# Attention's rows of maxima: turned by VectorE in blocks of 32 and put in order through DRAM, with a lead of 24 products

## The chip, the cores and the metric

The kernel runs on one core of a Trainium2 chip. The metric is the device time of one execution in microseconds (us); the time of a kernel is the median of its runs.

## What is computed

The program is a block of two layers on one sequence of 2048 tokens of width 512. The first layer adds causal attention with a linear position bias (16 heads of 32) and a choice between two experts; the second adds a linear attention with decay and a gated feed-forward part with ternary weights. Only the first attention is touched, and the rounding of the first expert's weights, which runs beside it.

```python
qkv = x @ Wqkv + bqkv
q, k, v = heads(q), heads(k), heads(v)          # 16 heads, 2048 tokens, 32 wide
scores = jnp.einsum('bhid,bhjd->bhij', q, k) * scale
scores = scores + alibi_causal_bias(s, NUM_HEADS)
attn = jax.nn.softmax(scores, axis=-1)          # subtracts each row's maximum
out = jnp.einsum('bhij,bhjd->bhid', attn, v)
return out.transpose(0, 2, 1, 3).reshape(b, s, 512) @ Wo + bo
```

## The kernel before

The stages follow one another: normalisation and the projections to q, k and v, then the attention (about 168 to 892 us of the profile), then the output projection, the experts, the linear attention and the ternary part. All of the change lies in `attention_stage`.

**Pairs, chunks, steps.** Heads are taken in 8 pairs p, the queries of a pair in 4 chunks c of 512, so there are 32 chunks n = 4p + c. Chunk c has 4, 8, 12 or 16 steps of 128 keys each (`kt`), 40 steps g in a pair and 320 in all. In a step TensorE multiplies keys by queries into `att_scores` (`score`, L853, and L856 on the diagonal), ScalarE takes the exponential of it into `att_probs` (L935), and two steps later TensorE multiplies that by the values into `att_outp` (`sums`, L870). A score waits for the exponential two steps before it.

**The maxima.** Softmax has to subtract each query's maximum before the exponential. The maximum is put into the product itself: the query operand `qs` has two more rows (SROWS on), which hold the negated maximum in two parts, one rounded and the rest. So the maxima of a chunk must be known before its first score. They come from a first pass over the same products, with the queries on the partitions: for each of 320 units (t, g) a pair of products (`unit_product`, L822, with L825 on the diagonal; one for each head h) goes into one of two banks `att_unit`, and VectorE reduces each to a column of `att_maxes` (`take`, L953). This pass runs LEAD = 22 units ahead of the steps: in step g TensorE does score(g), the first product of unit g + 22, sums(g - 2), and the second product. Before step 0 there are 22 units by themselves.

**Turning a chunk's maxima.** When the last unit of a chunk is reduced, VectorE makes `negmax` (L962), its rounded part (L963) and the rest (L964), three small operations one behind the other. The result stands with the queries on the partitions and has to lie along a row. TURN_AFTER = 2 units later TensorE transposes the tile `turned` against an identity into the first bank of `att_unit` (L832), VectorE copies 16 rows of 128 out of it (L971), and ScalarE issues four DMAs (L918) that write these rows into the two rows of the query operand, four pieces of 512 B each. The first score of the chunk waits for them (`row_in`). The first product of the unit at hand stands behind sums(g - 2) in such a step, as the bank is taken.

**What else runs there.** ScalarE copies each chunk's sums out (L909) and rounds the first expert's weights in 16 pieces (`ws.hi`, L145, of a stage tile `att_wstage` that POOL loads), in every second step from g = 25 on. POOL loads those weights, makes their low parts, and quantises the ternary weights; its loads and stores are DMAs of its own queue. SyncE loads a pair's operands: the first three chunks' queries of pair p + 2 when score(40p + 24) is issued, and, when sums(40p - 1) is done, the last chunk's queries, the keys and the values of pair p + 1 (the values in pieces of 256 B), with the stores of the chunks between. Operand tiles are borrowed from buffers of the experts, so the queries are named `moew_wal`, `moew_wbl`, `route_wah` and the like in the rows.

Queues in the profile: q1 holds SyncE's DMAs, q0 POOL's, q10 ScalarE's.

## Time and profile before

| | |
|---|---|
| runs | 1853.96, 1854.16, 1855.44 us (median 1854.16) |
| the profiled execution | 1851.68 us, its span 1850.0 us |
| mean granted TensorE clock | 0.947 of full speed |
| TensorE (PE) busy | 1670.8 us, 90% of the span |
| VectorE (DVE) busy | 939.7 us, 51% |
| ScalarE (ACT) busy | 590.2 us, 32% |
| GpSimd (POOL) busy | 648.4 us, 35% |

The page lists costly groups of instructions with their busy time and with the idle time in front of them on their engine, and names what ended that idle time (the releaser). An idle engine costs nothing unless it is the one that the others wait for. A timeline row gives the start, the duration, and in brackets the idle time before it and its releaser; one row may join several instructions (x2). ACTq, SPq and POOLq rows are the time that an engine spends on issuing DMAs. The clock column PEclk is the share of full speed granted to TensorE.

### The profile page before, as it was taken

The page shows a single profiled execution, that of the slowest core. Times are in us where ns is not written, and L with a number is a line of the kernel's source. Part 1 is how long each engine was busy: PE and PEld are TensorE (multiplying, and loading weights), DVE is VectorE, ACT ScalarE, POOL GpSimd, SP SyncE. Part 2 cuts the span into 40 slices and gives each one's busy share as a digit, 9 for nine tenths or more (in the row PEclk, how much of TensorE's full clock was granted, in tenths as well). Part 3 has the DMA queues.
Part 4 walks back from the last instruction along what each step waited for, and adds up shares of the span by engine and source line. Part 5 has one row for each costly group of instructions (what it writes and reads, how often), then busy time and mean ns, then how long its engine had stood idle before and what let it go on. Part 6 is the DMA issues. An engine that isn't in the chain of part 4 may idle for free. (4 is left out here: it accounts for less than half of the span.)

```text
span 1850.0 us, 22875 instructions
## 1 busy us (share of the span) xinstructions
PE 1670.8 (90%) x8402; PEld 1095.5 (59%) x8402; DVE 939.7 (51%) x1572; ACT 590.2 (32%) x809; POOL 648.4 (35%) x530
## 2 busy tenths in 40 slices
PE   5998999999999999999697999939999993699997
PEld 4885444444444444443476777727777772488886
DVE  7764665566656566663243555534654553122222
ACT  3210254444444444445221212244323321122221
POOL 4000323758777886600235666623110110000000
PEclk9997699999999999999798999969999996799999
DMA  6877235343525353500462121134030211701210
GB/s 232 272 231 191 31 85 114 92 96 111 136 71 130 109 106 81 133 10 6 142 233 91 52 69 53 56 132 154 20 115 1 92 47 57 267 21 71 91 45 23
DMA packets 97302, 188.28 MB, mean 102 GB/s; under 512 B 26779, under 2 KB 36395, under 8 KB 95323
## 3 DMA queue, kind: packets, MB, share of 16 engines
q1 hardware_dynamic: 72206, 119.66, 22.8%
q0 software_dynamic: 13648, 51.61, 9.3%
q10 hardware_dynamic: 11344, 15.63, 2.7%
q8 instruction: 65, 1.06, 0.3%
q14 instruction: 39, 0.31, 0.1%
HBM read 121.71 MB, written 64.90 MB: 101 GB/s over the span
## 5 line engine op out<-in xcount | busy, mean ns | idle before, releaser
L953 DVE TENSOR_REDUCE att_maxes<-att_unit 128x1 f32<-128x512 f32 (+3 forms) x640 | 385.4, 611 | 253.3 <-PE att_unit L822 150.7
L935 ACT ACTIVATE att_probs<-att_scores 128x1024 f32<-128x1024 f32 (+1 forms) x320 | 285.5, 895 | 375.0 <-PE att_scores L853 184.0
L870 PE MATMUL att_outp<-att_probs,att_vs 128*64 128x512 f32 (+3 forms) x1280 | 307.3, 559 | 0.0
L822 PE MATMUL att_unit<-route_wbh,route_wah 100*128 100x512 f32 (+2 forms) x320 | 149.3, 483 | 12.0 <-PEq L57 6.4
L1487 PE MATMUL glu_u<-glu_xh,glu_w 128*128 128x512 f32 x352 | 139.4, 396 | 18.7 <-DMA glu_xl<-zn_lo 18.7
L822 PE MATMUL att_unit<-moew_wbl,moew_wal 100*128 100x512 f32 (+2 forms) x320 | 139.7, 444 | 0.7
L1488 PE MATMUL glu_u<-glu_xl,glu_w 128*128 128x512 f32 x352 | 139.1, 395 | 0.0
L822 PEld LDWEIGHTS att_unit<-route_wbh,route_wah 100*128 100x128 f32 x320 | 65.6, 208 | 121.5 <-DVE att_maxes L953 82.4
L822 PEld LDWEIGHTS att_unit<-moew_wbl,moew_wal 100*128 100x128 f32 x320 | 60.8, 192 | 118.8 <-DVE att_maxes L953 82.2
L1546 DVE TENSOR_TENSOR glu_hid<-glu_sig,glu_u 128x512 f32<-128x512 f32 x44 | 30.2, 687 | 169.1 <-ACT glu_sig L1526 169.1
L1560 POOL DMA_DIRECT2D out<-glu_y x4 | 3.2, 790 | 311.8 <-DVE glu_y L1551 251.2
L853 PE MATMUL att_scores<-moew_wal,moew_wbl 102*128 102x512 f32 (+2 forms) x320 | 107.6, 408 | 3.1 <-ACT att_probs L935 3.1
L853 PE MATMUL att_scores<-route_wah,route_wbh 102*128 102x512 f32 (+2 forms) x320 | 106.8, 406 | 0.0
L870 PEld LDWEIGHTS att_outp<-att_probs,att_vs 128*64 128x64 f32 x1280 | 63.9, 136 | 69.4 <-issue 56.0
L2086 POOL TENSOR_TENSOR lin_sig<-lin_o_copy,lin_sig 128x512 f32<-128x512 f32 x16 | 20.4, 1273 | 218.1 <-ACT lin_o_copy L1955 218.1
L1487 PEld LDWEIGHTS glu_u<-glu_xh,glu_w 128*128 128x128 f32 x352 | 67.5, 192 | 33.5 <-issue 19.1
L1497 PE MATMUL glu_down<-glu_w,glu_hh 128*128 128x512 f32 x176 | 70.2, 399 | 15.2 <-DVE glu_hl L1539 15.2
L1398 POOL TENSOR_SCALAR moe_r<-moe_z,route_f 128x512 f32<-128x512 f32 x34 | 69.1, 2033 | 25.5 <-DVE moe_z L1332 24.8
L1488 PEld LDWEIGHTS glu_u<-glu_xl,glu_w 128*128 128x128 f32 x352 | 67.4, 192 | 14.1
L1526 ACT ACTIVATE glu_sig<-glu_u 128x512 f32<-128x512 f32 x44 | 26.3, 598 | 148.2 <-PE glu_u L1488 148.2
L853 PEld LDWEIGHTS att_scores<-moew_wal,moew_wbl 102*128 102x128 f32 x320 | 59.7, 197 | 21.7 <-issue 12.5
L1498 PE MATMUL glu_down<-glu_w,glu_hl 128*128 128x512 f32 x176 | 69.6, 396 | 0.0
(276 smaller groups left out, 3417.1 us busy)
## 6 DMA issues: line engine op xcount, KB each, us to landing
att_q_raw<-in_w POOLq DMA_DIRECT2D x48, 352.0 KB, 3.9
w_ternary<-att_q_out POOLq DMA_DIRECT2D x24, 352.0 KB, 2.6
glu_w<-w_ternary ACTq DMA_DIRECT2D x9, 768.0 KB, 11.9
xn<-qkv_x SPq DMA_DIRECT2D x4, 1024.0 KB, 7.9
q_hi<-qkv_hi SPq DMA_DIRECT2D x16, 256.0 KB, 3.3
q_lo<-qkv_lo SPq DMA_DIRECT2D x16, 256.0 KB, 4.3
k_hi<-qkv_hi SPq DMA_DIRECT2D x16, 256.0 KB, 2.9
k_lo<-qkv_lo SPq DMA_DIRECT2D x16, 256.0 KB, 3.7
```

The source lines that it names most:

```text
L822: last = pe.matmul(unit[:, h, 0:cover], qs[par][0:SROWS, h, t * P:(t + 1) * P], ks[par][0:SROWS, h, g * CH:g * CH + cover], start=True, st ...
L853: last = pe.matmul(scores[:, g % 2, h, start:CH], ks[par][:, h, kt * P:(kt + 1) * P], qs[par][:, h, c * CH + start:(c + 1) * CH], start=Tr ...
L870: last = pe.matmul(outp[v_cols(h), c % 2, off:CH], vs[p % 2][:, kt, v_cols(h)], probs[:, g % 4, h, off:CH], start=kt == 0, stop=kt == TT * ...
L935: act.activation(probs[:, g % 4, :, off:CH], scores[:, g % 2, :, off:CH], ACT.Exp).then_inc(exped, 1)
L953: dve.tensor_reduce(maxes[:, h, t, g:g + 1], unit[:, h, 0:width], AX.X, ALU.max).then_inc(unit_taken, 1)
L1398: pool.tensor_scalar(r[:, half, :], z[:, half, :], 0.0, rt.f1[:, j:j + 1], ALU.max, ALU.mult).then_inc(relued, 1)
L1487: pe.matmul(u[:, n % 2, :], w[:, k, s], xh[par][:, k, :], start=k == 0, stop=False)
L1488: last = pe.matmul(u[:, n % 2, :], w[:, k, s], xl[par][:, k, :], start=False, stop=k == KT - 1)
L1497: pe.matmul(down[:, t, :], hh[:, n % 2, s], w3[:, f, :], start=f == 0, stop=False)
L1498: last = pe.matmul(down[:, t, :], hl[:, n % 2, s], w3[:, f, :], start=False, stop=f == GT - 1)
L1526: act.activation(sig[:, n % 2, :], u1[:, n % 2, :], ACT.Sigmoid).then_inc(sig_ready, 1)
L1546: dve.tensor_tensor(hid[:, n % 2, :], sig[:, n % 2, :], u2[:, n % 2, :], ALU.mult).then_inc(hid_ready, 1)
```

## The change

- LEAD goes from 22 to 24: two more units stand before step 0, and the first pass is two units further ahead.
- The transpose on TensorE and the copy on VectorE are gone, and with them the order in which the first product stands behind the sums. VectorE transposes the tile `turned` itself, in blocks of 32 x 32, as a fourth small operation. The columns of `turned` are laid out otherwise, so that each block turned is a block of a row.
- The four small operations stand behind one reduction each: behind the two reductions of the unit after the chunk's last, and the two of the next. Before, the three stood together behind the last unit.
- The blocks are not in the order of a row. ScalarE stores them with four DMAs (`store_rows`, L888 of the changed kernel, 16 pieces of 128 B each) into a DRAM tensor `maxima`, and two steps later, when all four have landed, fetches the chunk's two rows with one DMA (`fetch_rows`, L894). The waits stand on ScalarE's queue, ahead of the exponentials that follow.
- The first expert's rounding (L145) takes every third step from g = 25 on, to g = 70, and not every second, to g = 55.

SyncE's and POOL's code is as before.

The diff, shortened where nothing changes:

```diff
 NS = len(MAIN)
...
 CHUNK_END = [sum(TT * (b + 1) for b in range(c + 1)) for c in range(NCH)]
-LEAD, TURN_AFTER = 22, 2
+LEAD, STORE_AFTER, FETCH_AFTER = 24, 4, 6
         pool.wait_ge(self.idx_in, 16)
-def attention_stage(nc, early, aq_d, ak_d, qh_d, ql_d, kh_d, kl_d, v_d, att_d, sum_d, rt, route_d, w, ahead, ternary):
+def attention_stage(nc, early, aq_d, ak_d, qh_d, ql_d, kh_d, kl_d, v_d, rows_d, att_d, sum_d, rt, route_d, w, ahead, ternary):
         maxes = st.sb("maxes", [P, 2, QT, NCH])
...
         turned = st.sb("turned", [P, P])
-        split = turned[:, 0:2 * 2 * TT].rearrange("p (a h t) -> p a h t", a=2, h=2)
-        rows = [st.sb(f"rows{i}", [2 * 2 * TT, P], F32R) for i in range(2)]
+        split = turned[:].rearrange("p (t a h) -> p a h t", t=TT, h=2)[:, 0:2]
+        rows = [st.sb(f"rows{i}", [P, TT, HD]) for i in range(2)]
         att = st.sb("att", [P, 2, CH])
...
         pair_in = [st.sem(f"pair_in{i}") for i in range(2)]
-        v_in, row_in = ([st.sem(f"{n}{i}") for i in range(2)] for n in ("v_in", "row_in"))
+        v_in, row_in, rows_stored = ([st.sem(f"{n}{i}") for i in range(2)] for n in ("v_in", "row_in", "rows_stored"))
         unit_made, unit_taken = st.sem("unit_made"), st.sem("unit_taken")
-        max_step, rows_made, rows_ready = st.sem("max_step"), st.sem("rows_made"), st.sem("rows_ready")
+        max_step, rows_ready = st.sem("max_step"), st.sem("rows_ready")
         scored, exped, summed = st.sem("scored"), st.sem("exped"), st.sem("summed")
...
         MAX_LINKS = 3
-        SPLIT_FROM = 25
+        SPLIT_FROM, SPLIT_EVERY = 25, 3
         NG, NN = NPAIR * NS, NPAIR * NCH
...
             return slice(h * 2 * HD, (h + 1) * 2 * HD)
-        def turns_before(v):
-            done = [n for n in range(NN) if last_unit_of(n) + TURN_AFTER <= v]
-            return done, [n for n in done if last_unit_of(n) + TURN_AFTER == v]
         def load_values(eng, p):
...
                 last.then_inc(unit_made, 1)
-            def turn(n, v):
-                pe.wait_ge(max_step, (n + 1) * MAX_LINKS)
-                if v:
...
             def score(g):
...
                 if kt == 0:
-                    pe.wait_ge(row_in[n % 2], (n // 2 + 1) * 64)
+                    pe.wait_ge(row_in[n % 2], (n // 2 + 1) * 16)
                 if g % NS == 0:
...
                     router.ranks(pe)
-                _, now = turns_before(v)
-                for n in now:
-                    turn(n, v)
...
                 for h in range(2):
...
                 v = g + LEAD
-                now = turns_before(v)[1]
                 score(g)
-                for n in now:
-                    turn(n, v)
-                if v < NG and not now:
+                if v < NG:
                     unit_product(v, 0)
...
                 if v < NG:
-                    if now:
-                        turned_before(v)
-                        unit_product(v, 0)
                     unit_product(v, 1)
...
                 act.activation(att[:, c % 2, :], outp[:, c % 2, :], ACT.Copy).then_inc(copied, 1)
-            def max_rows(n):
+            def store_rows(n):
+                act.wait_ge(rows_ready, n + 1)
+                for r in range(2 * 2):
+                    act.dma_start(rows_d[n, r, :].rearrange("(t b q) -> b t q", t=TT, q=HD), rows[n % 2][r:P:HD, :, :]
+                                  ).then_inc(rows_stored[n % 2], 16)
+            def fetch_rows(n):
                 p, c = divmod(n, NCH)
-                act.wait_ge(rows_ready, n + 1)
-                for part in range(2):
-                    for h in range(2):
...
+                act.wait_ge(rows_stored[n % 2], (n // 2 + 1) * 64)
+                act.dma_start(qs[p % 2][SROWS:SROWS + 2, :, c * CH:(c + 1) * CH].bitcast(F32),
+                              rows_d[n].rearrange("(a h) q -> a h q", h=2)).then_inc(row_in[n % 2], 16)
+            def chunks_at(g, later):
+                return [n for n in range(NN) if max(last_unit_of(n) + later - LEAD, -1) == g]
+            def move_rows(g):
+                for n in chunks_at(g, STORE_AFTER):
+                    store_rows(n)
+                for n in chunks_at(g, FETCH_AFTER):
+                    fetch_rows(n)
             router.load(act)
             load_values(act, 0)
-            for n in rows_at(-1):
-                max_rows(n)
+            move_rows(-1)
             for g in range(NG):
...
                     copy_out((g - 3) // NS, MAIN[(g - 3) % NS][0])
-                for n in rows_at(g):
-                    max_rows(n)
-                if g >= SPLIT_FROM and g % 2 and (g - SPLIT_FROM) // 2 < len(ahead):
...
+                move_rows(g)
+                piece, between = divmod(g - SPLIT_FROM, SPLIT_EVERY)
+                if g >= SPLIT_FROM and not between and piece < len(ahead):
+                    ws.hi(act, piece)
             copy_out(NPAIR - 1, NCH - 1)
...
         def _(dve):
-            def take(v):
+            def take(v, h):
                 t, g = UNITS[v % NS]
                 width, _ = unit_span(t, g)
-                for h in range(2):
-                    dve.wait_ge(unit_made, 2 * v + h + 1)
-                    dve.tensor_reduce(maxes[:, h, t, g:g + 1], unit[:, h, 0:width], AX.X, ALU.max).then_inc(unit_taken, 1)
...
+                dve.wait_ge(unit_made, 2 * v + h + 1)
+                dve.tensor_reduce(maxes[:, h, t, g:g + 1], unit[:, h, 0:width], AX.X, ALU.max).then_inc(unit_taken, 1)
+            def finish_max(n, link):
                 c = n % NCH
-                dve.wait_ge(unit_taken, 2 * (last_unit_of(n) + 1))
-                if n:
-                    dve.wait_ge(rows_made, n)
...
+                if link == 0:
+                    dve.wait_ge(unit_taken, 2 * (last_unit_of(n) + 1))
+                    if n:
+                        dve.wait_ge(rows_ready, n)
+                    ins = dve.tensor_reduce(negmax[:], maxes[:, :, c * TT:(c + 1) * TT, 0:c + 1], AX.X, ALU.max, negate=True)
+                else:
+                    dve.wait_ge(max_step, n * MAX_LINKS + link)
+                if link == 1:
+                    ins = dve.tensor_copy(split[:, 0].bitcast(F32R), negmax[:])
+                if link == 2:
+                    ins = dve.tensor_tensor(split[:, 1].bitcast(F32R), negmax[:], split[:, 0], ALU.subtract)
+                if link == 3:
+                    if n >= 2:
+                        dve.wait_ge(rows_stored[n % 2], n // 2 * 64)
+                    dve.transpose(rows[n % 2][:].rearrange("p t q -> p (t q)"), turned[:]).then_inc(rows_ready, 1)
+                else:
+                    ins.then_inc(max_step, 1)
             router.count(dve)
             dve.wait_ge(turned_set, 1)
-            for v in range(NG + TURN_AFTER):
+            link_at = {2 * last_unit_of(n) + 2 + link: (n, link) for n in range(NN) for link in range(MAX_LINKS + 1)}
+            for v in range(NG + 2):
                 if v == LEAD:
                     router.places(dve)
-                for n in turns_before(v)[1]:
-                    take_rows(n)
-                if v < NG:
...
+                for h in range(2):
+                    if v < NG:
+                        take(v, h)
+                    if 2 * v + h in link_at:
+                        finish_max(*link_at[2 * v + h])
         @block.gpsimd
...
             w = ExpertWeights(wst, early, (i["W0a"], i["W1a"]), (i["W0b"], i["W1b"]), i["L0_Wo"])
-            attention_stage(nc, early, aq_d, ak_d, qh_d, ql_d, kh_d, kl_d, v_d, att_d, sum_d,
+            attention_stage(nc, early, aq_d, ak_d, qh_d, ql_d, kh_d, kl_d, v_d, dram("maxima", [NPAIR * NCH, 4, CH]), att_d, sum_d,
                             rt, (i["route_cst"], i["route_ids"], i["route_dump"], idx_d), w, w.first, ternary)
...
                 xg = [xst.sb(f"xg{n}", [P, D]) for n in range(2)]
```

VectorE, the end of the second chunk of a later pair. `att_maxes<-att_unit` is the reduction of a product, `att_negmax` and `att_turned` the small operations, `att_rows` the turned maxima. Before:

```order
L953 TENSOR_REDUCE att_maxes<-att_unit 128x1 x8
L962 TENSOR_REDUCE att_negmax<-att_maxes 128x8
L963 CAST att_turned<-att_negmax 128x8
L964 TENSOR_TENSOR att_turned<-att_negmax,att_turned 128x8
L953 TENSOR_REDUCE att_maxes<-att_unit 128x1 x2
L971 CAST att_rows<-att_unit 16x128
```

After:

```order
L933 TENSOR_REDUCE att_maxes<-att_unit 128x1 x9
L942 TENSOR_REDUCE att_negmax<-att_maxes 128x8
L933 TENSOR_REDUCE att_maxes<-att_unit 128x1
L946 CAST att_turned<-att_negmax 128x2x4
L933 TENSOR_REDUCE att_maxes<-att_unit 128x1
L948 TENSOR_TENSOR att_turned<-att_negmax,att_turned 128x2x4
L933 TENSOR_REDUCE att_maxes<-att_unit 128x1
L952 STREAM_TRANSPOSE att_rows<-att_turned 128x128
```

The small operations move from one cluster to four places, each behind a reduction, and the copy gives way to the transpose.

TensorE, a step in which a chunk's maxima are turned before, in the first pair. `att_scores` are the scores, `att_unit` the first pass, `att_outp` the sums, and L832 the transpose. Before:

```order
L822 MATMUL att_unit<-moew_wbl,moew_wal 128x512
L853 MATMUL att_scores<-route_wah,route_wbh 128x256
L856 MATMUL att_scores<-route_neg_k,route_ident 128x128
L853 MATMUL att_scores<-route_wah,route_wbh 128x256
L856 MATMUL att_scores<-route_neg_k,route_ident 128x128
L832 MATMUL att_unit<-route_cst,att_turned 128x128
L870 MATMUL att_outp<-att_probs,att_vs 64x384 x2
L822 MATMUL att_unit<-moew_wbl,moew_wal 128x256
```

After:

```order
L817 MATMUL att_unit<-moew_wbl,moew_wal 128x512
L837 MATMUL att_scores<-route_wah,route_wbh 128x256
L840 MATMUL att_scores<-route_neg_k,route_ident 128x128
L837 MATMUL att_scores<-route_wah,route_wbh 128x256
L840 MATMUL att_scores<-route_neg_k,route_ident 128x128
L817 MATMUL att_unit<-moew_wbl,moew_wal 128x256
L820 MATMUL att_unit<-route_neg_q,route_ident 128x128
L854 MATMUL att_outp<-att_probs,att_vs 64x384 x2
```

The transpose is gone, and the unit's first product stands ahead of the sums, as in every other step; it belongs to a unit two further on.

ScalarE, the start of the third chunk of the second pair. L935 (L916) is the exponential, L909 (L883) the copy of a chunk's sums, L145 the rounding. Before:

```order
L145 ACTIVATE route_wbh<-att_wstage 128x512
L935 ACTIVATE att_probs<-att_scores 128x2x256
L909 ACTIVATE att_att<-att_outp 128x512
L935 ACTIVATE att_probs<-att_scores 128x2x128
L145 ACTIVATE route_wbh<-att_wstage 128x512
L935 ACTIVATE att_probs<-att_scores 128x1024
L918 DMA moew_wal<-att_rows 1x4x128 x4
L935 ACTIVATE att_probs<-att_scores 128x1024
L145 ACTIVATE route_wbh<-att_wstage 128x512
```

After:

```order
L883 ACTIVATE att_att<-att_outp 128x512
L916 ACTIVATE att_probs<-att_scores 128x2x128
L888 DMA maxima<-att_rows 4x4x32 x4
L145 ACTIVATE route_wbh<-att_wstage 128x512
L916 ACTIVATE att_probs<-att_scores 128x1024 x2
L894 DMA moew_wal<-maxima 2x2x512
L916 ACTIVATE att_probs<-att_scores 128x1024
L883 ACTIVATE att_att<-att_outp 128x512
L145 ACTIVATE route_wbh<-att_wstage 128x512
```

The four DMAs stand one exponential earlier and write to DRAM, and the one that reads it back stands two exponentials behind them.

## Rows read from the trace of the kernel before

**Rows 1.** Timeline of ACT, a full step and one without units.
```profile
510.59 1.02 ACT L935 ACTIVATE att_probs<-att_scores 128x1024 f32<-128x1024 f32 x1 [1.13 <-PE att_scores L853]
...
871.22 1.02 ACT L935 ACTIVATE att_probs<-att_scores 128x1024 f32<-128x1024 f32 x1 [0.65 <-PE att_scores L853]
```

**Rows 2.** Waits, 216 to 889 us: in total, times, the longest.
```profile
PEld att_unit L832 <- DVE att_turned L964: 9.2, 8, 2.0
...
PE att_unit L832 <- DVE att_maxes L953: 6.8, 9, 1.6
```

**Rows 3.** Timeline of PE in a step that turns: start, duration, work, idle before.
```profile
711.25 0.64 PE L853 MATMUL att_scores<-moew_wal,moew_wbl 102*128 102x512 f32 x2
711.72 0.27 PE L832 MATMUL att_unit<-route_cst,att_turned 128*128 128x128 f32 x1
711.92 1.08 PE L870 MATMUL att_outp<-att_probs,att_vs 128*64 128x512 f32 x4
...
713.51 0.63 PE L853 MATMUL att_scores<-moew_wal,moew_wbl 102*128 102x512 f32 x2
714.22 0.38 PE L822 MATMUL att_unit<-route_wbh,route_wah 100*128 100x256 f32 x1
```

**Rows 4.** The page's costliest group: busy us, mean ns, idle before.
```profile
L953 DVE TENSOR_REDUCE att_maxes<-att_unit 128x1 f32<-128x512 f32 (+3 forms) x640 | 385.4, 611 | 253.3 <-PE att_unit L822 150.7
```

**Rows 5.** Timeline of PE ahead of step 0, units alone.
```profile
190.64 0.45 PE L832 MATMUL att_unit<-route_cst,att_turned 128*128 128x128 f32 x1 [0.63 <-DVE att_maxes L953]
191.46 1.22 PE L822 MATMUL att_unit<-route_wbh,route_wah 100*128 100x512 f32 x2 [0.37 <-DVE att_rows L971]
...
195.71 1.40 PE L822 MATMUL att_unit<-route_wbh,route_wah 100*128 100x512 f32 x2 [0.18 <-DVE att_maxes L953]
```

**Rows 6.** Timeline of ACT around a wait for a weight piece.
```profile
309.66 1.02 ACT L935 ACTIVATE att_probs<-att_scores 128x1024 f32<-128x1024 f32 x1 [0.21 <-PE att_scores L853]
317.37 0.63 ACT L145 ACTIVATE route_wbh<-att_wstage 128x512 fp32r<-128x512 f32 x1 [6.68 <-DMA att_wstage<-in_W0b]
...
330.00 1.02 ACT L935 ACTIVATE att_probs<-att_scores 128x1024 f32<-128x1024 f32 x1 [1.25 <-PE att_scores L853]
```

**Rows 7.** Busy times (PE, PEld, DVE, ACT, POOL), PEclk, DMA share, GB/s.
```profile
318.00:329.00 11.00, 10.04 (x28) 4.29 (x28) 3.46 (x5) 4.65 (x7) 5.41 (x6) 0.53 0.52 129
```

**Rows 8.** Timeline of ACT, the same seven exponentials in a later pair.
```profile
575.53 1.02 ACT L935 ACTIVATE att_probs<-att_scores 128x1024 f32<-128x1024 f32 x1 [0.62 <-PE att_scores L853]
...
588.17 1.02 ACT L935 ACTIVATE att_probs<-att_scores 128x1024 f32<-128x1024 f32 x1 [0.70 <-PE att_scores L853]
```

**Rows 9.** Timelines of ACT and PE while the first queries are loaded.
```profile
610.48 0.38 ACT L935 ACTIVATE att_probs<-att_scores 128x256 f32<-128x256 f32 x1 [1.58 <-PE att_scores L856]
...
619.35 0.48 PE L853 MATMUL att_scores<-route_wah,route_wbh 102*128 102x512 f32 x1
...
695.70 0.38 ACT L935 ACTIVATE att_probs<-att_scores 128x256 f32<-128x256 f32 x1 [1.58 <-PE att_scores L856]
```

**Rows 10.** ScalarE's DMA queue, 619.2 to 620.9 us: packets, MB, share.
```profile
q10 hardware_dynamic: 32, 0.01, 3.6%
```

**Rows 11.** ScalarE's DMA queue, 702.4 to 703.3 us: packets, MB, share.
```profile
q10 hardware_dynamic: 32, 0.01, 10.2%
```

**Rows 12.** Timelines of ACT and PE while keys are loaded.
```profile
567.81 0.38 ACT L935 ACTIVATE att_probs<-att_scores 128x256 f32<-128x256 f32 x1 [1.09 <-PE att_scores L856]
569.86 2.42 ACTq L918 DMA_DIRECT2D route_wah<-att_rows  x4
...
577.01 0.40 PE L853 MATMUL att_scores<-route_wah,route_wbh 102*128 102x512 f32 x1
```

**Rows 13.** ScalarE's DMA queue, 572.8 to 580.3 us.
```profile
q10 hardware_dynamic: 32, 0.01, 0.8%
```

**Rows 14.** DMAs of line 231, four bytes a partition, to DRAM.
```profile
DMA to landing us min/median/max: 7.6/12.0/12.8
```

**Rows 15.** The page's DMA issues: count, KB each, us to landing.
```profile
w_ternary<-att_q_out POOLq DMA_DIRECT2D x24, 352.0 KB, 2.6
```

More of the change, by code:

```diff
@@ L826, in unit_product @@
                 last.then_inc(unit_made, 1)
-            def turn(n, v):
-                pe.wait_ge(max_step, (n + 1) * MAX_LINKS)
-                if v:
-                    pe.wait_ge(unit_taken, 2 * min(v, NG) - 1)
-                pe.transpose(unit[:, 0, 0:P], turned[:], cst[:, 0, :]).then_inc(rows_made, 1)
-            def turned_before(v):
-                done, now = turns_before(v)
-                if now:
-                    pe.wait_ge(rows_ready, len(done))
             def score(g):
@@ L894, in _ @@
                 if v < NG:
-                    if now:
-                        turned_before(v)
-                        unit_product(v, 0)
                     unit_product(v, 1)
@@ L937, in _ @@
                     copy_out((g - 3) // NS, MAIN[(g - 3) % NS][0])
-                for n in rows_at(g):
-                    max_rows(n)
-                if g >= SPLIT_FROM and g % 2 and (g - SPLIT_FROM) // 2 < len(ahead):
-                    ws.hi(act, (g - SPLIT_FROM) // 2)
+                move_rows(g)
+                piece, between = divmod(g - SPLIT_FROM, SPLIT_EVERY)
+                if g >= SPLIT_FROM and not between and piece < len(ahead):
+                    ws.hi(act, piece)
             copy_out(NPAIR - 1, NCH - 1)
@@ L965, in finish_max @@
-                assert chain.n == MAX_LINKS
-            def take_rows(n):
-                dve.wait_ge(rows_made, n + 1)
-                if n >= 2:
-                    dve.wait_ge(row_in[n % 2], n // 2 * 64)
-                dve.tensor_copy(rows[n % 2][:], unit[0:2 * 2 * TT, 0, 0:P]).then_inc(rows_ready, 1)
+                if link == 0:
[5 more added lines that the diff above has]
+                    dve.wait_ge(max_step, n * MAX_LINKS + link)
@@ L973, in _ @@
             router.count(dve)
             dve.wait_ge(turned_set, 1)
-            for v in range(NG + TURN_AFTER):
+            link_at = {2 * last_unit_of(n) + 2 + link: (n, link) for n in range(NN) for link in range(MAX_LINKS + 1)}
+            for v in range(NG + 2):
                 if v == LEAD:
                     router.places(dve)
-                for n in turns_before(v)[1]:
-                    take_rows(n)
-                if v < NG:
-                    take(v)
-                for n in range(NN):
-                    if last_unit_of(n) == v:
-                        finish_max(n)
+                for h in range(2):
[3 more added lines that the diff above has]
+                        finish_max(*link_at[2 * v + h])
```

11 lines of the change are left out of this document (removed).

## The prediction, written before the changed kernel ran

> **What bounds the kernel now.** I read four views in this order. The timeline of ScalarE first: in the attention stage a full step takes 2.15 us, of which the exponential is 1.02 and 1.13 are spent waiting for the scores; a step that has no units any more takes 1.67 [rows 1]. So TensorE sets the pace, and what leaves its stream leaves the time. Then the waits of the stage, to see where TensorE itself waits; the largest that the change touches are at the transpose L832 [rows 2]. Then TensorE's timeline in one step that turns [rows 3], and last ScalarE's timeline with its DMA queue at the places where the rows of maxima move, since the change puts a wait in there.
>
> All sums are made against the profiled execution, 1851.68 us, which is 2.48 below the median of the runs; I add that back at the end.
>
> **Gains, part by part.**
>
> *The transpose in the loop.* A step that turns lasts from 711.25 to 713.51, 2.26 us against 2.15: 0.11 more, for 0.20 of transpose less what it overlaps. In the step behind it the first product begins 0.71 after the score and not 0.47, as its bank was given back late: 0.24 [rows 3]. I found the second part at about two of four turns, so 0.11 + 0.12 = 0.23 a turn. Of 32 turns 30 stand in the loop: 6.9 us.
>
> *The waits at L832.* The weight load and the product of the transpose wait 9.2 and 6.8 us, 17 times [rows 2]. A weight load's wait lies in part beside the product ahead of it, and without the transpose the unit's own product may wait for its reduction. I count half as path, 8.5, and let 2 come back: 6.5 (bounds 0 and 16).
>
> *What VectorE does instead.* Its small operations now stand behind one reduction each. A reduction takes 0.61 in the mean [rows 4], so two leave 0.93 of a full step free, 0.46 behind each; the three old operations have 8 elements a partition and fit. The transpose of 128 x 128 is in no row. It writes a quarter of what a reduction reads; between nothing and 0.61 I take 0.2, near the quarter, which fits as well. Cost nothing; if cover fails, a whole 0.61 less 0.46 is 0.15 in each of 32 chunks, 5 us.
>
> *Ahead of step 0.* Two turns there wait 0.63 and 0.37 and not the 0.18 of a plain unit [rows 5]: 0.82 each, 1.6 us.
>
> *The rounding.* At 310.68 ScalarE comes to a weight piece that has not landed and waits 6.68 us for it [rows 6]. The exponentials behind it go on late, TensorE idles, and from 318 to 329 its granted clock is 0.53, near the 1.2 GHz level [rows 7]. From the first exponential to the seventh it takes 20.34 us [rows 6]; the same seven take 12.64 in a later pair [rows 8]. With a piece every third step this piece comes due at step 58 and not 47, behind the burst of loads. The burst then falls on the piece of step 49, three earlier in the list. The stage tile has two buffers, so a load is issued when the piece two before it is rounded: it has six steps, 12.9 us, to land, not four, 8.6. The late one needed 8.6 + 6.7 = 15.3, so the next would be some 2.4 late. ScalarE has 1.13 to spare in a step and TensorE runs two scores ahead of the exponential; I take that to hide it, and the low clock to go with the wait. The gain is 7.7 us (bounds 0 and 7.7).
>
> Sum of gains: 6.9 + 6.5 + 1.6 + 7.7 = 22.7.
>
> **Costs.**
>
> *The lead.* Two units more by themselves take 1.40 + 0.18 = 1.58 each [rows 5], and two steps at the end lose theirs, 2.15 - 1.67 = 0.48 each [rows 1]: 3.2 - 1.0 = 2.2 us.
>
> *The way through DRAM.* The four stores are issued behind one exponential, the fetch behind the second next. Behind the waiting fetch stand on ScalarE's queue the exponential after it, the copy of a chunk's sums and the next exponentials, and TensorE's score two steps on waits for that exponential. So a store that lands late stops TensorE, where before the rows had until the chunk's first score. The limit, from the exponential before the stores: the score at 619.35 must not move, so the exponential starts by 618.33 and the fetch, 0.6 to issue (2.42 for four [rows 12]), by 617.7, which is 7.2 us behind 610.48 [rows 9]. The chunks outside the bursts (n odd, and the even ones that no load meets) I count at nothing: the limit leaves 5.0 us between the last store's issue, at about +2.2, and its landing.
>
> In 12 chunks the stores meet SyncE's loads. Six meet the queries (n divisible by 4). The rows of before moved there from 619.2 to 620.9 [rows 10], through 10.4 us behind the exponential; in the next pair by 703.3 [rows 11], 7.6 behind 695.70 [rows 9]. Mean 9.0 against 7.2: 1.8 x 6 = 10.8 us. They waited behind data that was issued ahead of them, so that the stores go out 2 us earlier helps little.
>
> Six meet the keys and values (n = 4p + 2). There the limit is 577.01 - 1.02 - 0.6 = 575.4, 7.6 behind 567.81 [rows 12], and all pieces moved between +5.0 and +12.5 [rows 13], issued from +2.05 on. Issued at +0.4, they should move some 2 us earlier, so that pieces land about +3 to +10.5, and the last of the stores later than the mean, at about +8.4: 0.8 x 6 = 5.0 us (bounds 0 and 2.9 x 6 = 17). The fetch then queues behind the values; I count on its being there for the chunk's first score, five steps on.
>
> A store of 128 B pieces to DRAM is in no row. The nearest from below is one of 352 KB, 2.6 us to landing [rows 15]; from above pieces of 4 bytes a partition, 7.6 to 12.8 [rows 14]. Under 5 us costs nothing in a calm chunk. A piece of 128 B is nearer to the first by what it carries, so I add nothing beyond the queueing.
>
> Sum of costs: 2.2 + 10.8 + 5.0 = 18.0. Balance -4.7: 1851.68 - 4.7 = 1847.0, and with 2.48 to the median **1849.5**.
>
> **Rivals.**
>
> *The stores overtake the loads.* That the old rows stood still for 6 to 8 us speaks against it, but these went into SBUF and had no one waiting at once, and in the key burst they trickled through beside the loads [rows 13]. If each queue gets its turn, no store is late, and the 15.8 us of the two bursts fall away: 1849.5 - 15.8 = 1833.7. The Trainium skill ("DMA: Bandwidth & Descriptors", Queues, rings and completion order) says that an engine goes round the queues for which it has work; by that rule the time is this 1834. The trace agrees for the keys and disagrees for the queries, where nothing of ScalarE's queue moved until 619.2. Chance 0.20.
>
> *Small stores land late in the bursts (slower).* 64 pieces a chunk go to DRAM, each with its own write. The three stores of 4-byte pieces took at least 7.6 and the large ones 2.6 [rows 14, 15], 5.0 more; if half of that, 2.5, comes on top in the 12 burst chunks, where there is no room left, the cost is 30 us: 1849.5 + 30 = 1879.5. It decides from 0.4 us a burst chunk on (4.7 / 12), which is little. For it: the rows at line 231. Against it: those fell in busy stretches too, and a calm chunk has 5 us to spare. The Trainium skill (the same page, Specifications) says that below 512 B the DMA engines read, modify and write; no row here shows that for 128 B. Chance 0.28.
>
> *The rounding's gain does not come.* If the wait only moves to another piece, or the clock falls elsewhere, 7.7 is lost: 1857.2. For it: the burst of loads is still there, and a late fetch idles TensorE in the same way. Chance 0.10.
>
> *The change does not do what it says* would mean that TensorE's waits for the maxima stay, as VectorE's operations push the reductions back; that is the 5 us above and lies in the forecast's own range.
>
> **How the numbers follow.** The forecast's case has 0.42, with its own range 1843 to 1856 (term by term: the waits at L832 and the key burst move it by some 6). A difference of 0.2%, 3.7 us, is about what a measurement of this kernel can tell. So faster means below 1850.5: from the forecast's case 0.24, all of the overtaking, 0.20, together 0.44. Within 0.2%, up to 1857.9: 0.15 of the forecast's case and 0.03 of the lost rounding, 0.18. Slower: 0.28, 0.07 and 0.03, 0.38. The range reaches from the overtaking, 1834, to 1876, which leaves out the upper half of the late stores.
>
> **What would show it.** Right: no transpose on TensorE; steps of 2.15 where chunks used to turn; no wait of ScalarE for `att_wstage` over 1 us; a full clock from 318 to 329; and six waits of ScalarE's fetch of about 1.8 and six of 0.8 us. Stores that land within 4 us in the query bursts show the overtaking; fetch waits of 3 us and more, with exponentials late behind them, the late stores. The forecast is wrong altogether if the stores are late in calm chunks too, since that multiplies by 31, or if the fetch comes behind the values and TensorE's wait at a chunk's first score is what grows.

## The result and the profile after

The changed kernel takes 1880.0 us in the median (1868.95 to 1888.8, 4 runs) against 1854.8. The two medians stand as 1.014 to 1; the ratio on record, from all runs, is 1.0105, with a 95% interval from 1.0061 to 1.015. It is slower by 1%, and 1880 lies above the range (1834 to 1876). Two kernels below had one execution far off all others, 3928 us in e6_cluster and 8847 us in e8_split2, and the ratios go by the rest. Its profiled execution took 1873.8 us, 22.1 more than the one of before. The last operation of ScalarE in the attention tells where most of that came about: 889.63 before; below the changed kernel, and e2_no_dram, in which nothing on ScalarE waits for a store.

```profile
906.37 0.60 ACT L883 ACTIVATE att_att<-att_outp 128x512 f32<-128x512 f32 x1 [1.07 <-PE att_outp L854]
```

```profile
870.52 0.60 ACT L883 ACTIVATE att_att<-att_outp 128x512 f32<-128x512 f32 x1 [1.07 <-PE att_outp L854]
```

So within the attention the change gains 19.1 us where the stores hold nobody up, and loses 35.9 where they do: 16.7 net. The other 5.4 of the 22.1 come later, in stages that the change doesn't touch.

The waits of the attention stage in the changed kernel, 216 to 906 us (total, times, longest):

```profile
ACT att_probs L916 <- DMA maxima<-att_rows: 44.2, 9, 9.3
ACT route_wah L145 <- DMA maxima<-att_rows: 5.7, 1, 5.7
ACT route_wbh L145 <- DMA att_wstage<-in_W0b: 2.9, 1, 2.9
```

No row of L832 is left [rows 2], and the wait for a weight piece fell from 6.7 to 2.9. In their place ScalarE waits for its stores. At the worst one, the first chunk of the fourth pair, ScalarE's timeline reads:

```profile
443.80 0.38 ACT L916 ACTIVATE att_probs<-att_scores 128x256 f32<-128x256 f32 x1 [1.58 <-PE att_scores L840]
443.81 2.23 ACTq L888 DMA_DIRECT2D maxima<-att_rows  x4
446.14 1.03 ACT L916 ACTIVATE att_probs<-att_scores 128x1024 f32<-128x1024 f32 x1 [1.96 <-PE att_scores L837]
447.46 1.02 ACT L916 ACTIVATE att_probs<-att_scores 128x1024 f32<-128x1024 f32 x1 [0.29 <-PE att_scores L837]
457.02 0.64 ACTq L894 DMA_DIRECT2D moew_wal<-maxima  x1
457.76 1.02 ACT L916 ACTIVATE att_probs<-att_scores 128x1024 f32<-128x1024 f32 x1 [9.28 <-DMA maxima<-att_rows]
```

The fetch goes out 13.2 us behind the exponential ahead of the stores. TensorE does the rest of its queue and then stands (its timeline), and from 456 to 465 us its granted clock is 0.62, a mean over both levels: from 457.4 to 464.0 it is 0.50, the 1.2 GHz level (PEclk, third from the end, in the rows of windows):

```profile
458.83 1.22 PE L837 MATMUL att_scores<-route_wah,route_wbh 102*128 102x512 f32 x2 [5.85 <-ACT att_probs L916]
```

```profile
456.00:465.00 9.00, 6.17 (x15) 2.49 (x15) 2.55 (x6) 4.35 (x5) 7.19 (x14) 0.62 0.07 16
...
457.40:464.00 6.60, 5.17 (x11) 2.29 (x11) 1.62 (x4) 3.36 (x4) 5.77 (x12) 0.50 0.09 22
```

The DMA queues of the changed kernel: from 443.8 to 450 only SyncE's queue moves; from 450 to 455.7 ScalarE's 80 packets go through beside it, and none after; the fetch is issued 1.3 us behind that end. The last row is a calm chunk, 468.3 to 471.4, where all 80 are through in 3 us.

```profile
q1 hardware_dynamic: 44, 0.27, 86.9%
...
q1 hardware_dynamic: 208, 0.96, 75.1%
q10 hardware_dynamic: 80, 0.01, 1.8%
...
q10 hardware_dynamic: 80, 0.01, 1.9%
```

This burst is not a plain one, though. In the first row SyncE's 44 packets take 86.9% of 16 engines for 6.2 us, 2.0 us each; in the second, 208 packets take 0.33 us each. POOL had sent its store of line 231, four bytes a partition to DRAM [rows 14], 4.8 us ahead of the load, and SyncE's packets are slow until about when it has landed (POOL's timeline). The same stands in this pair's burst in e1_late_fetch, e5_both_late, e6_cluster and e10_cluster_late, where POOL's store goes out 0.6 to 1.1 us ahead and the load's packets at first take over 3.0 us each; in the other bursts of these kernels they take 0.4:

```profile
438.99 0.57 POOL L231 DMA_DIRECT2D w_sums<-att_q_below  x1 [0.29 <-POOL att_q_below L200]
448.23 0.55 POOL L233 DMA_DIRECT2D att_q_total<-w_sums  x1 [8.66 <-DMA w_sums<-att_q_below]
```

Over the six chunks that meet the queries, the last piece of a store moved 7.6 to 11.8 us behind the exponential (mean 8.96), and the fetch was issued at 9.66, 10.60, 13.22, 9.97, 11.55 and 9.20 (mean 10.7).

### The profile page after: what moved, and what is told of

It reads as the page before. It is cut to its first block and busy times, and to the rows that moved or that the text cites. A ratio compares the mean times of both kernels' runs of the same rounds, so it can differ in the third digit from the quotient of the medians.

```text
span 1872.1 us, 22749 instructions
## 1 busy us (share of the span) xinstructions
PE 1675.6 (90%) x8370; PEld 1096.5 (59%) x8370; DVE 940.9 (50%) x1572; ACT 589.0 (31%) x809; POOL 648.4 (35%) x530
## 3 DMA queue, kind: packets, MB, share of 16 engines
q1 hardware_dynamic: 72206, 119.66, 22.7%
## 5 line engine op out<-in xcount | busy, mean ns | idle before, releaser
L933 DVE TENSOR_REDUCE att_maxes<-att_unit 128x1 f32<-128x512 f32 (+3 forms) x640 | 391.8, 615 | 271.6 <-PE att_unit L817 166.5
L916 ACT ACTIVATE att_probs<-att_scores 128x1024 f32<-128x1024 f32 (+1 forms) x320 | 285.5, 896 | 387.1 <-PE att_scores L840 171.3
L817 PE MATMUL att_unit<-route_wbh,route_wah 100*128 100x512 f32 (+2 forms) x320 | 154.0, 491 | 11.0 <-PEq L57 6.4
L837 PEld LDWEIGHTS att_scores<-route_wah,route_wbh 102*128 102x128 f32 x320 | 61.6, 204 | 21.7 <-ACT att_probs L916 19.1
```

Of the source, the lines that this page charges most:

```text
L817: last = pe.matmul(unit[:, h, 0:cover], qs[par][0:SROWS, h, t * P:(t + 1) * P], ks[par][0:SROWS, h, g * CH:g * CH + cover], start=True, st ...
L837: last = pe.matmul(scores[:, g % 2, h, start:CH], ks[par][:, h, kt * P:(kt + 1) * P], qs[par][:, h, c * CH + start:(c + 1) * CH], start=Tr ...
L916: act.activation(probs[:, g % 4, :, off:CH], scores[:, g % 2, :, off:CH], ACT.Exp).then_inc(exped, 1)
L933: dve.tensor_reduce(maxes[:, h, t, g:g + 1], unit[:, h, 0:width], AX.X, ALU.max).then_inc(unit_taken, 1)
```

## Experiments

Two theories. **W**: the loss is ScalarE's wait for stores that queue beside SyncE's loads. **S**: it is the rest of the change (the lead, the spread operations, TensorE's new order). All ratios are against runs of the kernel before on the same chip; its median there was 1858 to 1862 us and its runs spread from 1845 to 1878, so the times are read by their ratios.

**e1_late_fetch**

```diff
                 for n in chunks_at(g, FETCH_AFTER):
-                    fetch_rows(n)
+                    if n % NCH:
+                        fetch_rows(n)
+                for n in chunks_at(g, FETCH_AFTER + 8):
+                    if n % NCH == 0:
+                        fetch_rows(n)
```

> The changed kernel, but the fetch of each pair's first chunk (n divisible by 4) stands 10 steps behind its stores and not 2, still 7 steps ahead of the chunk's first score. Theory W (ScalarE's wait for the stores beside the load of the queries is the loss): in the changed kernel's trace the fetch is issued 9.7, 10.6, 13.2, 10.0, 11.6 and 9.2 us behind the exponential ahead of the stores, where 7.1 costs nothing, 21.6 us in all, and TensorE's granted clock falls behind four of the six stalls, some 6 us more. With no wait there both go: about 27 us off the changed kernel, 1853 from the median 1880, 1846 from its profiled execution. Rival S (the small operations behind each pass, the lead of 24 and the new order on TensorE cost time): the time stays above 1870, and ScalarE's waits only move.

1840.75 us (1836 to 1850, 10 runs), ratio 0.9901 [0.9864, 0.9937]. W holds, and more came back than the 27 us it named: its profiled execution is 34.0 us under the changed kernel's. S falls: all of its parts are in this kernel, which beats the kernel before by 1%.

**e2_no_dram**

```diff
-                    act.dma_start(rows_d[n, r, :].rearrange("(t b q) -> b t q", t=TT, q=HD), rows[n % 2][r:P:HD, :, :]
-                                  ).then_inc(rows_stored[n % 2], 16)
...
+                    dst = qs[p % 2][SROWS + r // 2:SROWS + r // 2 + 1, r % 2, c * CH:(c + 1) * CH].bitcast(F32)
+                    act.dma_start(dst.rearrange("a (b x) -> a b x", x=P), rows[n % 2][r:P:HD, :, :].rearrange("b t q -> b (t q)")
+                                  ).then_inc(row_in[n % 2], 16)
...
-                for n in chunks_at(g, FETCH_AFTER):
-                    fetch_rows(n)
```

`fetch_rows` is gone, and the waits on `rows_stored` are on `row_in`. What this kernel leaves out is the order: a chunk's maxima do not stand in the order of its queries.

> The changed kernel without the way through DRAM: four DMAs write VectorE's turned blocks straight into the operand's rows, in four pieces of 512 B each as in the kernel before, and nothing on ScalarE waits for them. The maxima then stand in another order within a chunk than the queries (the part that is left out), which changes no count or size of work. Theory W: all waits of ScalarE for stores are gone, those beside the keys too (some 3 us), and 31 fetches are not issued: 2 to 5 us under e1_late_fetch, about 1849, and with the gains as predicted it may reach 1834. Rival S: above 1870.

1835.3 us (1834 to 1839, 4 runs), ratio 0.9872 [0.9817, 0.9927]. This is what the gains are worth by themselves; the prediction had 20.5 (22.7 less 2.2 for the lead), the attention gained 19.1. Against this kernel the changed one loses, chunk by chunk, 28.6 us in the six bursts of queries, 4.1 in three chunks beside keys and values, and 4.7 where the first pair's third chunk has its stores, beside no load of SyncE at all; the rest differs by 1.6 the other way.

**e3_before_split3**: the kernel before with the rounding in every third step.

```diff
-                if g >= SPLIT_FROM and g % 2 and (g - SPLIT_FROM) // 2 < len(ahead):
-                    ws.hi(act, (g - SPLIT_FROM) // 2)
+                piece, between = divmod(g - SPLIT_FROM, SPLIT_EVERY)
+                if g >= SPLIT_FROM and not between and piece < len(ahead):
+                    ws.hi(act, piece)
```

> The kernel before with one part of the change alone: the first expert's rounding in every third step. If the gain of 7.7 us that the prediction put on it is real, 1854.8 becomes 1847. The rival: the wait for a weight piece or the low clock only moves elsewhere, and the time stays within 3.7 us of 1854.8.

1850.5 us, ratio 0.9946 [0.9908, 0.9985]: about 10 us faster, with 7.7 inside the interval. The second pair took 84.6 us and not 92.9. ScalarE still waits for a piece:

```profile
318.31 0.63 ACT L145 ACTIVATE route_wbh<-att_wstage 128x512 fp32r<-128x512 f32 x1 [3.72 <-DMA att_wstage<-in_W0b]
```

That is the 2.4 that the prediction had as late and hidden, 3.7 and nearly hidden; no low clock follows it. In this profile the sixth pair takes 7.8 us more than in the kernel before, with a granted clock of 0.51 from 644.5 to 654.7 us, so its attention is only 3.3 us shorter. Why the clock fell there is open.

**e4_late_queries**: the changed kernel, the loads moved and not the fetch.

```diff
-                    sp.wait_ge(scored, p * NS + NS - QT)
+                    sp.wait_ge(scored, p * NS + NS - QT + 5)
```

> The changed kernel, but SyncE loads the queries of the pair after next five steps later, behind the point where the stores have landed. Theory W says that the stores are late because they queue beside this load: without it they land as in a calm chunk (last piece 3.0 us behind the exponential), the six stalls and the clock's falls go, and the time is that of e1_late_fetch within 4 us. Rival Q (stores of 128 B pieces to DRAM are slow in landing by themselves): the stalls stay, and the time stays above 1870. If the later load comes too late for the next pair's first pass, TensorE would wait there and the time would rise again.

1849.7 us (1839 to 1867), ratio 0.992 [0.9882, 0.9957]. Rival Q falls: in five of the six chunks the same stores of 128 B pieces now land at once. But the time is 9 us over e1_late_fetch, where W named 4 at most. ScalarE's timeline where the queries used to load:

```profile
525.57 2.22 ACTq L888 DMA_DIRECT2D maxima<-att_rows  x4
527.89 1.02 ACT L916 ACTIVATE att_probs<-att_scores 128x1024 f32<-128x1024 f32 x1 [1.94 <-PE att_scores L837]
529.23 1.02 ACT L916 ACTIVATE att_probs<-att_scores 128x1024 f32<-128x1024 f32 x1 [0.31 <-PE att_scores L837]
529.23 0.64 ACTq L894 DMA_DIRECT2D route_wah<-maxima  x1
```

Five of the six fetches went out within 4.0 us, one at 7.6, with its pieces through at 3.0 and POOL's store of line 231 out since 1.1 us ahead of it. The profiled execution is 10 us over e1_late_fetch, since a chunk beside the keys had its stores late this time: fetch at 15.4 us, 10 us lost there. SyncE had begun that load 1.1 us ahead of the stores; in e1_late_fetch it began 0.3 us behind them. That opened the next question, why the stores beside the keys are sometimes late.

**e5_both_late**, and again as **e12_both_late_again**: e1_late_fetch, and also the fetch beside the keys two steps later.

```diff
                 for n in chunks_at(g, FETCH_AFTER):
-                    if n % NCH:
+                    if n % 2:
                         fetch_rows(n)
+                for n in chunks_at(g, FETCH_AFTER + 2):
+                    if n % NCH == 2:
+                        fetch_rows(n)
```

> As e1_late_fetch, and the fetch of the chunks that meet the keys and values (n = 4p + 2) stands four steps behind its stores and not two. In e1_late_fetch the third chunk's fetch waits until 9.4 us behind the exponential, 2.3 too long, and its second chunk takes 3.5 us more than before; of the six in the loop none waits beyond 7.1 in that profile, but in e4_late_queries one did, until 15.4, and cost 10. Theory W: the 3.5 us go, 1837 against 1840.8 for e1_late_fetch, and the spread of the runs (1836 to 1850) gets narrower, towards that of e2_no_dram (1834 to 1839). Rival: a fetch so late comes behind the values, the chunk's first score waits on TensorE, and the time is 1841 or more.

1839.0 us (1836 to 1840, 4 runs), ratio 0.9877 [0.9817, 0.9937]; the 3.5 us in the first pair came back.

> e5_both_late once more, so that the three others have it on their own chip: 1836 to 1841, and its interval against the kernel before gets narrower.

1835.2 us (1830 to 1840, 10 runs), ratio 0.9871 [0.9839, 0.9903]. The rival shows only as a trace: the first score waits for a fetch once, 1.1 us. This profile's first pair takes longer than e5_both_late's, 4.4 us of it in its second chunk. The stores aren't the reason: ScalarE waits for none of them there. From 215 to 228 us the granted clock is 0.50, where it was 1.00 in e5_both_late: the low clock at the start of the stage lasted longer.

**e6_cluster**: e1_late_fetch, the four small operations in one place.

```diff
-            link_at = {2 * last_unit_of(n) + 2 + link: (n, link) for n in range(NN) for link in range(MAX_LINKS + 1)}
+            links_at = {2 * last_unit_of(n) + 3: n for n in range(NN)}
...
-                    if 2 * v + h in link_at:
-                        finish_max(*link_at[2 * v + h])
+                    if 2 * v + h in links_at:
+                        for link in range(MAX_LINKS + 1):
+                            finish_max(links_at[2 * v + h], link)
```

> As e1_late_fetch, but VectorE's four small operations stand in one cluster, behind the second reduction of the unit after the chunk's last. The prediction took 2 us of waits to remain with one operation behind each pass. If the spreading is worth something, the cluster makes a product of TensorE wait in each of 30 chunks: 0.2 to 0.3 us each, 6 to 9 in all, 1847 to 1850. If the gain is the transpose's leaving TensorE alone, it stays at 1841 within 3.

1874.7 us (1857 to 1885 but for the one), ratio 1.0053 [1.0011, 1.0095], 34 us over e1_late_fetch by the medians and 28 by the ratios, and neither guess was right. The profiled execution took 1885.5 us, 11 over the median. In it most chunks outside the loads agree with e1_late_fetch within 0.2 us; four beside the keys had their fetch at 11.5 to 14.9 us. VectorE's timeline in this kernel shows why:

```profile
477.52 0.17 DVE L946 TENSOR_REDUCE att_negmax<-att_maxes 128x8 f32<-128x24 f32 x1
477.73 1.57 DVE L950 CAST att_turned<-att_negmax 128x8 fp32r<-128x8 f32 x1
```

and TensorE's, waiting for the reduction behind it:

```profile
480.48 0.51 PE L817 MATMUL att_unit<-moew_wbl,moew_wal 100*128 100x512 f32 x1 [1.53 <-DVE att_maxes L937]
```

The exponential ahead of the stores comes 1.7 us later in this chunk, but the loads, which SyncE issues on sums that are done already, do not. So the loads now stand ahead of the stores (issues of SyncE and ScalarE, e6_cluster; the chunk of that row):

```profile
481.61 0.32 SPq L369 DMA_DIRECT2D route_wah<-q_hi  x1
...
482.91 2.29 ACTq L888 DMA_DIRECT2D maxima<-att_rows  x4
...
485.42 0.59 SPq L763 DMA_DIRECT2D att_vs<-v  x1
497.81 0.64 ACTq L894 DMA_DIRECT2D moew_wal<-maxima  x1
```

In e1_late_fetch the same chunk has them the other way round, and the fetch is issued 6.8 us behind the stores' first issue and not 14.9:

```profile
472.00 2.29 ACTq L888 DMA_DIRECT2D maxima<-att_rows  x4
472.29 0.32 SPq L369 DMA_DIRECT2D route_wah<-q_hi  x1
...
476.81 0.38 SPq L763 DMA_DIRECT2D att_vs<-v  x1
478.81 0.64 ACTq L894 DMA_DIRECT2D moew_wal<-maxima  x1
```

**e7_lead22**: e1_late_fetch with `LEAD, STORE_AFTER, FETCH_AFTER = 22, 4, 6`.

> As e1_late_fetch with the lead of the kernel before, 22. By the prediction two units more ahead cost 2.2 us: 1838.5. The rival: the lead also keeps stores and fetches out of each other's way, the fourth chunk's fetch comes in the last step before its first score, TensorE waits there in eight pairs, and the time is 1843 or more. The unchanged stages behind the attention, 5.7 us longer in e1_late_fetch than before, would tell whether the lead has to do with that.

1944.3 us, ratio 1.045 [1.0384, 1.0517]: far from the forecast 1838.5 and beyond what its rival named, so this run puts no price on the lead. The stores beside the keys are now issued when nearly all of the load is, 3.4 to 5.3 us behind its first, and their fetches go out 11.3 to 14.8 us behind the exponential. ScalarE's longest waits and TensorE's for the fetched rows, 216 to 970 us:

```profile
ACT att_probs L920 <- DMA maxima<-att_rows: 53.1, 6, 10.4
PEld att_scores L837 <- DMA route_wah<-maxima: 17.2, 4, 9.5
```

**e8_split2** and **e11_split2_late**: e1_late_fetch and e5_both_late with `SPLIT_EVERY = 2`.

> As e1_late_fetch with the first expert's rounding in every second step again. The wait for a weight piece (6.7 us) and the low clock behind it come back: 7.7 us, 1848.5. The rival: in the shifted program the piece has landed by then, and the time stays at 1841.

1855.6 us, ratio 0.9978 [0.9937, 1.0019], 15 us over e1_late_fetch and not 7.7. In the profile 6.9 us of it stand where the weight piece is waited for, and 10 more in two chunks beside keys with late stores (fetches at 8.5 and 12.1 us).

> e5_both_late with the rounding in every second step: the price of that part alone, with no late stores over it. e8_split2 lost 6.9 us in pair 1, where the weight piece is waited for, and 10 more beside late stores. The prediction's 7.7: 1847. Less than 3 us would mean that the wait is not what costs.

1844.1 us (1836 to 1852), ratio 0.9908 [0.9874, 0.9943], 8.9 over its twin e12_both_late_again. The wait is back, and the second pair takes 6.2 us more than in the twin:

```profile
322.29 0.63 ACT L145 ACTIVATE route_wbh<-att_wstage 128x512 fp32r<-128x512 f32 x1 [8.44 <-DMA att_wstage<-in_W0b]
```

**e10_cluster_late**: e5_both_late with e6_cluster's edit.

> e5_both_late with VectorE's four small operations in one cluster. e6_cluster took 34 us more than e1_late_fetch, but in its trace all of that stands in chunks whose fetch was held by late stores beside the keys (until 11.5 to 14.9 us); the steps of the other chunks agree to 0.1 us. Theory W: the spreading is worth nothing, and with the fetch two steps later the time is that of e5_both_late within 3: 1839, as far as the stores land by 9 us. Rival C: the cluster itself makes the stores late, and the time stays above 1855.

1854.0 us (1845 to 1878), ratio 0.9969 [0.9931, 1.0007], 19 us over its twin. Here W's figure was wrong and rival C's nearer: the cluster does make the stores late, and two steps more for the fetch don't cover a store that lands at 15. Fetches beside the keys went out at 15.3 and 10.5 us.

**e9_lead26**: the changed kernel with one number changed.

```diff
-LEAD, STORE_AFTER, FETCH_AFTER = 24, 4, 6
+LEAD, STORE_AFTER, FETCH_AFTER = 26, 4, 6
```

> The changed kernel with the lead at 26 and nothing else: every store and fetch stands two steps earlier against the exponentials, and so ahead of SyncE's loads instead of in them (the queries are loaded from step 24 of a pair on, the stores then stand at step 21; keys and values from step 3 on, the stores at 1). Theory W (where the stores meet the loads is all that matters): the waits go with no fetch put off, the fetches are issued at most 7.1 us behind the exponential, and the time is that of e5_both_late plus 2.2 us for two more units by themselves: 1841. Rival L (a longer lead makes it worse): 1860 and more. At a lead of 22 all six stores beside the keys were late, 11.3 to 14.8 us, and the time was 1944.

1833.5 us (1832.9 to 1834.8, 4 runs), ratio 0.988 [0.9817, 0.9944]: the lowest median and the narrowest spread, though by the ratios e2_no_dram and both runs of both_late are its equals. ScalarE and SyncE around a chunk that before met the queries:

```profile
425.10 2.21 ACTq L888 DMA_DIRECT2D maxima<-att_rows  x4
429.40 0.32 SPq L369 DMA_DIRECT2D route_wah<-q_hi  x1
...
429.76 0.64 ACTq L894 DMA_DIRECT2D moew_wal<-maxima  x1
```

The stores go out 4.3 us ahead of the load and have landed before it begins. In the loop all fetches but two go out by 4.8 us (one at 7.3, one at 8.5). Its waits for stores, 216 to 870 us:

```profile
ACT route_wbh L145 <- DMA maxima<-att_rows: 0.9, 1, 0.9
```

The row counts only waits put down to the stores. In the fifth pair's last chunk ScalarE's wait of 3.72 us stands as one for TensorE, but ends with a fetch that was held for its stores until 8.5 us behind the exponential.

So most of the changed kernel's loss is one of place: by a lead of 24, stores and loads are issued at the same moment; by 26, the stores are ahead; by 22, behind. Beside the keys one can follow it across kernels: with the load's first DMA 0.2 us ahead of the stores to 0.3 behind, the fetch goes out at 5 to 9 us in the changed kernel; at 1.1 and 1.5 us ahead, at 15 (e4_late_queries, e10_cluster_late).

## Why the prediction was wrong, step by step

- **The gains held, as a sum.** Transpose, waits, prologue and lead came to 19.1 with the rounding in, 20.5 forecast. Only the rounding was measured by itself; e6_cluster and e7_lead22 were to price the spreading and the lead, and late stores covered both. VectorE's transpose takes 0.30 in the mean, 0.2 assumed:

```profile
L952 DVE STREAM_TRANSPOSE att_rows<-att_turned 128x128 f32<-128x128 f32 x32 | 9.6, 300 | 0.0
```

- **The rounding's 7.7** was right in size: 6.2 to 8.3 us in the second pair, in three kernels against their twins. The wait that stays is 2.9 to 3.9 us, where 2.4 were forecast.
- **The step that failed is the query burst's term, 1.8 x 6 = 10.8 us; it cost 28.6.** The mean at which data were through was right, 8.96 against 9.0, in part by luck: the burst shown, 11.8, had POOL's store in it, and the other five have 8.4. But "through" was read as "landed": the fetch goes out 1.7 us later in the mean, as packets that the queue has moved [rows 10, 11] are not yet a semaphore that ScalarE sees. That makes 3.5 a burst over the limit of 7.2 and not 1.8, 21.0 in all. The other 7.6 are what a stop of TensorE costs behind it: 7.1 of them lie in the four bursts behind which the granted clock fell (to 0.50 for 6.6 us in the burst shown), 0.5 in the two behind which it stayed full. The working had no term for it, although the clock after a stop stood in it, in rows 6 and 7, as a price of the kernel before.
- **The key burst's 5.0** measured 4.1 in this profile, right in size. But the term treats as one value what hangs on the order of issue. Which one comes depends on a microsecond on ScalarE. That is the likeliest reason why the runs of this kernel spread over 20 us and those of e9_lead26 over 2; no profile of the changed kernel's longest runs shows it.
- **A calm chunk was not at nothing.** The first pair's third chunk cost 4.7 us, which no term held. All 80 packets of its stores are through 3.0 us behind the exponential at 215.82, no load of SyncE runs, and yet ScalarE's wait ends 6.1 us later. Beside them are POOL's indirect DMAs, which write four bytes a partition to DRAM. Below, ScalarE's timeline, and the queues from 215.8 to 218.9 and from 218.9 to 225:

```profile
215.83 2.26 ACTq L888 DMA_DIRECT2D maxima<-att_rows  x4
224.97 0.64 ACTq L894 DMA_DIRECT2D route_wah<-maxima  x1
```

```profile
q10 hardware_dynamic: 80, 0.01, 1.9%
...
q0 software_dynamic: 160, 0.00, 2.0%
```

The same in e9_lead26 with POOL's store of line 231; it and ScalarE's stores land together:

```profile
583.29 2.21 ACTq L888 DMA_DIRECT2D maxima<-att_rows  x4
584.17 0.58 POOL L231 DMA_DIRECT2D w_sums<-att_q_below  x1 [0.30 <-POOL att_q_below L200]
591.66 0.55 POOL L233 DMA_DIRECT2D att_q_total<-w_sums  x1 [6.91 <-DMA w_sums<-att_q_below]
591.75 0.64 ACTq L894 DMA_DIRECT2D route_wah<-maxima  x1
```

The eleven profiles with a way through DRAM hold 330 chunks' stores from the third chunk on. Of these, 294 have no such write of POOL's beside them, and the longest there from last packet to landing is 2.4 us; of the 36 that have, 16 took 2.8 to 6.7. It does not happen beside each one, and no run moved POOL's writes, so this second cause is seen and not shown. With the burst at 443.8 us it bears on perhaps 9 of the 37 us lost (an estimate: the 4.7, and 4 by which that burst's 8.3 exceed the mean of the other five).
- **The rival with the nearest time, 1879.5, had the wrong mechanism.** It put the lateness on the size of ScalarE's own pieces. But 64 of them are through in 3.0 us in a calm chunk and have landed 0.7 us later, and in e4_late_queries in five of the bursts' six chunks too. The rule of the Trainium skill ("DMA: Bandwidth & Descriptors", Specifications) that below 512 B the engines read, modify and write has no price that shows here for these stores by themselves.
- **The stores did not overtake the loads.** The Trainium skill ("DMA: Bandwidth & Descriptors", Queues, rings and completion order) has an engine go round its queues. The trace agrees in part: ScalarE's pieces do move amid SyncE's (80 beside 208 packets), but a queue that has 6 us of data issued ahead is not passed at once.
- **The 5.4 us behind the attention** were forecast at nothing. They stand as 5.4 in the changed kernel's profile, 6.4 in e2_no_dram, 5.7 in e1_late_fetch, 3.4 in e9_lead26 and 1.4 in e3_before_split3. The stretches at a low clock lie elsewhere there; two of them between 973.5 and 994.5 before, between 993 and 1014 in the changed kernel. Why is open; no run was made for it.

## What to carry over

Where a wait on an engine's own queue hangs on a small DMA, what decided here is what stood ahead of that DMA in the engines' queues when it was issued, not its size. Line the issue times of the two queues up in the trace, and move the small one until it is clear by more than the jitter of either; here two units of lead took the ratio to the kernel before from 1.0105 to 0.988, some 40 us, for a first exponential that starts 2.7 us later. Packets that are through are not yet landed: read the end of the wait, and look for another engine's small writes to DRAM beside it. And price a stop of TensorE above its length when the profile shows a lower clock behind the stops that it already has.

## What the runs showed of the hardware

- A store's last packet and the end of a wait for it lie apart: at most 0.7 us in the changed kernel's last two chunks, which are calm, 0.9 to 2.4 in the six bursts, and 2.8 to 6.7 in 16 chunks of all profiles, in each of which POOL was writing four bytes a partition to DRAM.
- A `CAST` of 8 elements a partition took 1.57 us in the row of e6_cluster above; in the changed kernel it takes 0.67 in the mean and 2.07 at most:

```profile
L946 DVE CAST att_turned<-att_negmax 128x8 fp32r<-128x8 f32 x32 | 21.5, 671 | 0.0
```

- TensorE's idle 5.85 us up to 458.83 us stand with a granted clock of 0.50 from 457.4 to 464.0 us; from 465 to 470 it is full again.
